# Macaron block with RWKV attention on one core: first sequence up to its projections and last one behind them by halves of the tokens

## The chip, the cores and the metric

The kernel runs on one core of a Trainium2 chip. The metric is the device time of one execution in microseconds (us). The kernel before has a median of 196.46 us over 3 runs (195.55 to 196.58).

## What is computed

The input `x` is 8 sequences of 512 tokens with 256 channels, in float32. Three stages follow one another, each added to its input. Cut to what matters:

```python
x = x + 0.5 * ffn(layernorm(x), W_ffn)
x = x + attn(layernorm(x), ...)
x = x + 0.5 * ffn(layernorm(x), W_ffn)

def ffn(x, w):                  # ternary weight
    scale = max(mean(abs(w)), 1e-5)
    return x @ (clip(round(w / scale), -1, 1) * scale).T

def attn(x, ...):
    xm = x * time_mix + shift_by_one_token(x) * (1 - time_mix)
    k, v, r = xm @ Wk.T, xm @ Wv.T, xm @ Wr.T
    k = exp(min(k, 60)); kv = k * v
    decay, first_w = exp(-exp(time_decay)), exp(time_first)
    wkv = first_w * kv + scan_before(decay, kv)          # running sums along the tokens
    wk  = 1e-16 + first_w * k + scan_before(decay, k)
    return (sigmoid(r) * (wkv / wk)) @ Wo.T
```

## The kernel before, in words

A sequence `b` (0 to 7) is 4 blocks of 128 tokens (`j`); a half `h` is two of them. With channels on the partitions it is two chunks of 128 channels (`m`), each 128x512. Every sequence passes these steps, and each engine runs its own hand-ordered list of calls in which the sequences overlap:

- `ffn_first` (PE, L1167): the first ternary product, from `XT` (x turned, loaded so), one half of the tokens a call, into a token bank (banks 2 and 3). The mean and variance of x come from `stats` (DVE, L761 and L766), and GpSimd makes `rstd` of it (L312, a power). `residual(1, b, h)` (DVE, L827) adds.
- The second layernorm: sums of squares on ACT (L446), `rstd` and `shift` on GpSimd, `normalize` on ACT (L459). For sequence 0 alone DVE takes the statistics of X1 (`first_stats`, `first_variance`) and shares the normalising (`first_normalize`, L784).
- `turn(2, b)` (PE, L1158) transposes into the banks 0 and 1; `scale_mix` (ACT, L468) and `token_mix` (DVE, L839) make `XM`, the mix with the token before.
- `project` (PE, L1219): k, v and r, 128x512 a call, into a ring of four banks (4 to 7). The table PROJECTIONS says which bank.
- k: `clamp_k`, `exp_k`, `first_k` (ACT); `k_state` (DVE scan, L854), `denominator` (GpSimd, L325), `guess` (ACT, a first guess `Y0` of 1/WK by an exponential), `times_guess` (GpSimd, SS, L333), `square` (ACT). v: `key_value`, `v_state` (DVE scan, L859), `numerator` (L868). r: `tanh_r` (ACT), `gate` (DVE, L874).
- `numerator_times_guess` (GpSimd, L339), `linear` (DVE, L881) and `rwkv` (DVE, L888) finish the quotient in `WV`.
- `output_product` (PE, L1202), `residual(2, b, h)` (DVE, L831).
- The third layernorm, `turn(3, b)`, `high_half` (ACT) and `low_half` (DVE, L893) splitting the turned values in two float16 parts, `ffn_last` (PE, L1189), `residual(3, b, h)` (DVE, L811), `store` (the SP queue). For the last sequence the product is made of the turned X2 itself in float32 (`copy_turned` L523, `ffn_last` L1179), and `rstd` enters only in the last `residual` (L807), so that statistics and product run side by side.

The order of the work is written out by hand in each engine's list; waits are on semaphores. `warm_up` issues dummy matmuls (L1107) on PE: 7 at the start, 3 while the ternary weight is made, 3 while it is centred, 8 ahead of the first turn, 3 ahead of the first projection, 10 behind the last projection and 5 ahead of `turn(3, 6)`. The head is the stretch up to the first projection, the tail what lies behind the last one.

## Time and profile before

| What | Value |
|---|---|
| median of 3 runs | 196.46 us (195.55 to 196.58) |
| the profiled execution's own time | 196.48 us |
| its span, first to last instruction | 194.5 us |
| PE busy | 184.0 us, 95% |
| DVE busy | 169.4 us, 87% |
| ACT busy | 133.0 us, 68% |
| GpSimd (POOL) busy | 108.1 us, 56% |
| first projection starts | 21.98 us |
| last projection ends, by the chain | 173.02 us |

The profile is of one execution. Busy shares are averages over the span: head, middle and tail have different limits, so each is read from its own stretch. A matmul on float32 data appears as two records or more for each call in the code, and PE's busy time holds the dummy matmuls too. Times in the text are from the start of the span.

### The profile page before, as it was taken

How to read it: one execution, taken by the hardware profiler on the slowest of the kernel's cores; microseconds unless marked ns; L12 is line 12 of the kernel's file. 1: busy time of each engine (PE TensorE's matmuls, PEld its weight loads, DVE VectorE, ACT ScalarE, POOL GpSimd, SP SyncE). 2: the span in 40 equal slices, each digit the busy share in tenths (PEclk: the TensorE clock that was granted, in tenths of full speed). 3: DMA queues.
4: the chain of work that ended last, by engine and by line, in shares of the span. 5: the costliest groups of instructions: out<-in, count | busy, mean ns of one | idle time of the engine just before them, and what ended most of it. 6: DMA issues, size and time to landing. Idle time of an engine off the chain costs nothing. (4 is left out here: it accounts for less than half of the span.)

```text
span 194.5 us, 2876 instructions
## 1 busy us (share of the span) xinstructions
PE 184.0 (95%) x747; PEld 116.4 (60%) x747; DVE 169.4 (87%) x384; ACT 133.0 (68%) x318; POOL 108.1 (56%) x121
## 2 busy tenths in 40 slices
PE   7978999999999999999999899999998999998892
PEld 2465545645868486658757475766644745646771
DVE  2847869979999899999999999999989999988773
ACT  4002396697579988697959849899799698486220
POOL 2232233963894528965893559736971974595020
PEclk9999999999999999999999999999999999999999
DMA  5996330140033300011002000101002001011123
GB/s 171 384 413 273 109 109 3 56 160 2 0 96 120 110 5 0 0 55 55 3 0 108 2 0 3 54 2 54 0 31 77 2 3 54 4 51 54 57 95 121
DMA packets 5487, 14.07 MB, mean 72 GB/s; under 512 B 736, under 2 KB 736, under 8 KB 5472
## 3 DMA queue, kind: packets, MB, share of 16 engines
q1 hardware_dynamic: 5472, 13.90, 20.0%
q8 instruction: 6, 0.10, 0.2%
q14 instruction: 9, 0.07, 0.1%
HBM read 9.70 MB, written 4.19 MB: 71 GB/s over the span
## 5 line engine op out<-in xcount | busy, mean ns | idle before, releaser
L459 ACT ACTIVATE Z<-X,shift,rstd 128x256 f32<-128x256 f32 x58 | 30.9, 594 | 19.0 <-DVE shift L781 13.4
L325 POOL TENSOR_TENSOR WK<-FK,SK 128x512 f32<-128x512 f32 x16 | 22.2, 1401 | 34.6 <-ACT FK L489 15.3
L1202 PE MATMUL bank<-w_o,WV 128*128 128x256 f32 x128 | 30.2, 382 | 2.4 <-DVE WV L888 1.7
L1167 PE MATMUL bank<-centred,XT 128*128 128x256 f32 x128 | 30.8, 391 | 1.0 <-DVE X L827 1.0
L1219 PE MATMUL bank<-XM,w_v 128*128 128x512 f32 x64 | 29.9, 592 | 0.0
L1219 PE MATMUL bank<-XM,w_r 128*128 128x512 f32 x64 | 29.8, 592 | 0.0
L1219 PE MATMUL bank<-XM,w_k 128*128 128x512 f32 x64 | 29.6, 596 | 0.0
L1202 PEld LDWEIGHTS bank<-w_o,WV 128*128 128x128 f32 x128 | 23.7, 190 | 9.9 <-issue 6.8
L1167 PEld LDWEIGHTS bank<-centred,XT 128*128 128x128 f32 x128 | 24.8, 198 | 6.9 <-issue 1.9
L312 POOL TENSOR_TENSOR rstd<-var_eps,half_power 128x4 f32<-128x4 f32 x24 | 26.1, 1086 | 3.6 <-POOL var_eps L306 1.9
L446 ACT ACTIVATE squares<-X,minus_mean 128x256 f32<-128x256 f32 x56 | 27.8, 501 | 0.1
L333 POOL TENSOR_TENSOR SS<-WK,Y 128x512 f32<-128x512 f32 x16 | 22.1, 1388 | 3.9 <-ACT Y L503 3.9
L339 POOL TENSOR_TENSOR WV<-WV,Y 128x512 f32<-128x512 f32 x16 | 22.1, 1384 | 3.1 <-DVE WV L874 3.1
L859 DVE TENSOR_TENSOR_SCAN SV<-decay_rows,KV 128x512 f32<-128x512 f32 x16 | 21.3, 1332 | 0.1
L854 DVE TENSOR_TENSOR_SCAN SK<-decay_rows,EK 128x512 f32<-128x512 f32 x16 | 19.8, 1245 | 0.3 <-ACT EK L482 0.3
L1219 PEld LDWEIGHTS bank<-XM,w_r 128*128 128x128 f32 x64 | 11.8, 190 | 12.1 <-issue 12.0
L1219 PEld LDWEIGHTS bank<-XM,w_k 128*128 128x128 f32 x64 | 11.8, 190 | 12.1 <-issue 11.9
L1219 PEld LDWEIGHTS bank<-XM,w_v 128*128 128x128 f32 x64 | 11.8, 190 | 11.7 <-issue 11.5
L1158 PEld LDWEIGHTS bank<-ident,Z 128*128 128x128 f32 x120 | 13.8, 141 | 5.1 <-issue 2.9
L827 DVE SCALAR_TENSOR_TENSOR X<-bank,rstd,X 128x256 f32<-128x256 f32 x32 | 13.8, 479 | 3.5 <-PE bank L1167 2.9
L1158 PE MATMUL bank<-ident,Z 128*128 128x128 f32 x120 | 15.9, 275 | 0.7 <-DVE Z L784 0.7
L503 ACT ACTIVATE Y<-WK 128x512 f32<-128x512 int32 x16 | 10.1, 630 | 6.6 <-POOL WK L325 6.6
(77 smaller groups left out, 297.0 us busy)
## 6 DMA issues: line engine op xcount, KB each, us to landing
XT<-x_turned SPq DMA_DIRECT2D x8, 512.0 KB, 3.8
X<-x SPq DMA_DIRECT2D x8, 512.0 KB, 4.7
out<-X SPq DMA_DIRECT2D x16, 256.0 KB, 2.0
w_f<-ffn_t SPq DMA_DIRECT2D x1, 256.0 KB, 2.7
w_k<-wk_t SPq DMA_DIRECT2D x1, 256.0 KB, 5.4
w_v<-wv_t SPq DMA_DIRECT2D x1, 256.0 KB, 6.4
...
```

Of the source, the lines that this page charges most:

```text
L312: nc.gpsimd.tensor_tensor(rstd[n][:, p], var_eps[n][:, p], half_power[:, :], ALU.pow).then_inc(rstd_ready[n], 1)
L325: nc.gpsimd.tensor_tensor(WK[:, p, m], FK[:, p, m], SK[:, p, m, 0:T], ALU.add).then_inc(wk_ready[m], 1)
L333: nc.gpsimd.tensor_tensor(SS[:, p, m], WK[:, p, m], Y0[:, p, m], ALU.mult).then_inc(s_ready[m], 1)
L339: nc.gpsimd.tensor_tensor(WV[:, p, m], WV[:, p, m], Y0[:, p, m], ALU.mult).then_inc(guessed_ready[m], 1)
L446: nc.scalar.activation(squares[n][:, j], XS[n - 1][:, b % depth[n - 1], j], ACT.Square, bias=minus_mean[n][:, p, j:j + 1], accum_out=squar ...
L459: nc.scalar.activation((Z2 if n == 2 else Z3)[:, j], XS[n - 1][:, b % depth[n - 1], j], ACT.Identity, bias=shift[n][:, p, j:j + 1], scale= ...
L854: nc.vector.tensor_tensor_scan(SK[:, b % 2, m, 1:T + 1], decay_rows[:, m], EK[:, b % 2, m], 0.0, ALU.mult, ALU.add).then_inc(k_state_ready ...
L859: nc.vector.tensor_tensor_scan(SV[:, b % 2, m, 1:T + 1], decay_rows[:, m], KV[:, b % 2, m], 0.0, ALU.mult, ALU.add).then_inc(v_state_ready ...
L1158: last = nc.tensor.transpose(turned[m][:, j * P:(j + 1) * P], rows[:, m * P:(m + 1) * P], ident[:, :])
L1167: last = nc.tensor.matmul(token_bank(1, b, h)[:, (j % 2) * C:(j % 2 + 1) * C], XT[:, b % NT, m, j * P:(j + 1) * P], centred[:, m], start=m ...
L1202: last = nc.tensor.matmul(token_bank(2, b, h)[:, (j % 2) * C:(j % 2 + 1) * C], WV[:, b % 2, m, j * P:(j + 1) * P], w_o[:, m], start=m == 0 ...
L1219: last = nc.tensor.matmul(ring_bank(b, kind, m)[:, :], w[:, c, m * P:(m + 1) * P], XM[:, b % 2, c], start=c == 0, stop=c == CH - 1)
```

## The change

What it does:

- SP queue: `load(0)` (x) is issued ahead of `load_turned(0)`. Some stores change places.
- Dummies: 5 instead of 3 behind the scale's product, 9 instead of 8 ahead of the first turn, none ahead of the first projection; in the tail none behind the last projection, 9 instead of 5 ahead of `turn(3, 6)`. In all 33 calls instead of 39.
- Head: sequence 0's statistics, rstd, residual, second statistics, normalising, turn, mix and the k and v projections go by halves of the tokens. The bank `turned[h]` then holds both channel chunks of one half. At the border between the halves one column is mixed by an instruction of its own.
- Tail: sequence 7's r projections, tanh, gate, product with the guess, linear and rwkv go by halves; the product with the guess moves from GpSimd to DVE. `output_product(7, 0)` waits for the first halves alone; the last turn, its copies, the last statistics and the last rstd go by halves.
- The orders of all engines' lists are new in the middle as well, and the bank tables with them.

The diff, cut (the semaphores, the bank tables and the reordered middles of the lists are left out):

```diff
-WARM_START, WARM_TERNARY, WARM_CENTRED = 7, 3, 3
-WARM_TURN, WARM_PROJECT, WARM_DRAIN, WARM_LAST_TURN = 8, 3, 10, 5
+WARM_START, WARM_TERNARY, WARM_CENTRED = 7, 5, 3
+WARM_TURN, WARM_LAST_TURN = 9, 9
...
             sp.dma_start(w_f[:, :, :], ffn_t).then_inc(ffn_loaded, 16)
             sp.dma_start(vecs[:, :, :], vectors).then_inc(vectors_loaded, 16)
+            load(0)
             load_turned(0)
-            load(0)
             sp.dma_start(w_k[:, :, :], wk_t).then_inc(w_loaded["k"], 16)
...
+            def half_inverse_std(n, b, h):
+
+                p = b % 2
+                half = slice(2 * h, 2 * h + 2)
+                var_sem, rstd_sem = (var_ready[n], rstd_ready[n]) if h else (half_var_ready[n], half_rstd_ready[n])
+                if n == 1:
+                    pool.wait_ge(mean_ready, 2 * (h + 1))
+                    nc.gpsimd.tensor_scalar(var_eps[1][:, p, half], mean_var[:, p, half, 1], inverse_scale_2[:, :],
+                                            eps_scaled[:, :], ALU.mult, ALU.add).then_inc(var_sem, 1)
+                elif n == 2:
+                    pool.wait_ge(first_mean_ready, 2 * (h + 1))
+                    nc.gpsimd.tensor_scalar(var_eps[2][:, p, half], first_mean_var[:, half, 1], 1.0, LN_EPS, ALU.mult,
+                                            ALU.add).then_inc(var_sem, 1)
+                else:
+                    pool.wait_ge(last_mean_ready, 2 * (h + 1))
+                    nc.gpsimd.tensor_scalar(var_eps[3][:, p, half], last_mean_var[:, half, 1], inverse_scale_2[:, :],
+                                            eps_scaled[:, :], ALU.mult, ALU.add).then_inc(var_sem, 1)
+                    for i in range(2):
+                        pool.wait_ge(z_ready[3][i], 2 * (b - 1))
+                pool.wait_ge(var_sem, b + 1 if h else 1)
+                nc.gpsimd.tensor_tensor(rstd[n][:, p, half], var_eps[n][:, p, half], half_power[:, half],
+                                        ALU.pow).then_inc(rstd_sem, 1)
...
+            def first_normalize(h):
+
+                act.wait_ge(first_shift_ready, h + 1)
+                j = 2 * h
+                nc.scalar.activation(Z2[:, j], X1[:, 0, j], ACT.Identity, bias=shift[2][:, 0, j:j + 1],
+                                     scale=rstd[2][:, 0, j:j + 1]).then_inc(z_ready[2][h], 1)
+
+            def first_scale_mix(m, h):
+                act.wait_ge(turned_ready[2] if h else half_turned_ready[2], 1)
+                nc.scalar.activation(XM[:, 0, m, columns(h)], turned[h][:, columns(m)], ACT.Identity,
+                                     scale=mix[:, m:m + 1]).then_inc((scaled_ready if h else half_scaled_ready)[m], 1)
 
...
+            first_normalize(0)
+            first_scale_mix(1, 0)
+            first_scale_mix(0, 0)
+            first_normalize(1)
+            first_scale_mix(0, 1)
+            first_scale_mix(1, 1)
...
+            def first_token_mix(m, h):
+                dve.wait_ge(dve_consts, 3 + CH + 1)
+
+                for chunk in range(CH):
+                    dve.wait_ge((scaled_ready if h else half_scaled_ready)[chunk], 1)
+                if h:
+
+                    nc.vector.scalar_tensor_tensor(XM[:, 0, m, T // 2:T // 2 + 1],
+                                                   turned[0][:, (m + 1) * T // 2 - 1:(m + 1) * T // 2],
+                                                   mix_rest[:, m:m + 1], XM[:, 0, m, T // 2:T // 2 + 1], ALU.mult,
+                                                   ALU.add).then_inc(edge_mixed_ready[m], 1)
+                lo, hi = h * T // 2 + 1, (h + 1) * T // 2
+                nc.vector.scalar_tensor_tensor(XM[:, 0, m, lo:hi], turned[h][:, m * T // 2:(m + 1) * T // 2 - 1],
+                                               mix_rest[:, m:m + 1], XM[:, 0, m, lo:hi], ALU.mult,
+                                               ALU.add).then_inc((mixed_ready if h else half_mixed_ready)[m], 1)
+
...
+            def last_gate(m, h):
+                dve.wait_ge(*((tanh_ready[m], SEQS) if h else (half_tanh_ready[m], 1)))
+                dve.wait_ge(wv_ready[m], SEQS)
+                rows = WV[:, LAST % 2, m, columns(h)]
+                nc.vector.scalar_tensor_tensor(rows, ring_bank(LAST, f"r{h}", m)[:, columns(h)], -1.0, rows, ALU.add,
+                                               ALU.mult).then_inc((gated_ready if h else half_gated_ready)[m], 1)
+
+            def last_times_guess(m, h):
+                dve.wait_ge(guess_ready[m], SEQS)
+                dve.wait_ge(*((gated_ready[m], SEQS) if h else (half_gated_ready[m], 1)))
+                rows = WV[:, LAST % 2, m, columns(h)]
+                nc.vector.tensor_tensor(rows, rows, Y0[:, LAST % 2, m, columns(h)],
+                                        ALU.mult).then_inc((guessed_ready if h else half_guessed_ready)[m], 1)
+
+            def last_linear(m, h):
+                dve.wait_ge(*((guessed_ready[m], SEQS) if h else (half_guessed_ready[m], 1)))
+                dve.wait_ge(s_ready[m], SEQS)
+                rows = WV[:, LAST % 2, m, columns(h)]
+                nc.vector.scalar_tensor_tensor(rows, SS[:, LAST % 2, m, columns(h)], -RC["root"], rows, ALU.add,
+                                               ALU.mult).then_inc((linear_ready if h else half_linear_ready)[m], 1)
+
+            def last_rwkv(m, h):
+                dve.wait_ge(square_ready[m], SEQS)
+                dve.wait_ge(*((linear_ready[m], SEQS) if h else (half_linear_ready[m], 1)))
+                rows = WV[:, LAST % 2, m, columns(h)]
+                nc.vector.scalar_tensor_tensor(rows, QQ[:, LAST % 2, m, columns(h)], RC["rest"], rows, ALU.add,
+                                               ALU.mult).then_inc((rwkv_ready if h else half_rwkv_ready)[m], 1)
+
...
-            stats(0)
+            first_stats(0)
+            centre()
+            first_stats(1)
             spread_decay()
+            residual(1, 0, 0)
+            first_x1_stats(0)
             residual(1, 0, 1)
-            residual(1, 0, 0)
-            first_stats(1)
-            first_stats(0)
-            first_variance()
+            first_x1_stats(1)
+            first_shift(0)
+            first_normalize(0)
+            first_shift(1)
             first_normalize(1)
+            first_token_mix(0, 0)
+            first_token_mix(1, 0)
             stats(1)
-            token_mix(0, 1)
-            token_mix(0, 0)
+            first_token_mix(0, 1)
+            first_token_mix(1, 1)
...
+            last_gate(0, 0)
             low_half(5, 1)
+            low_half(5, 0)
+            last_times_guess(0, 0)
             numerator(7, 1)
-            low_half(5, 0)
-            gate(7, 1)
+            last_gate(1, 0)
+            residual(3, 5, 1)
+            last_gate(1, 1)
+            last_linear(0, 0)
+            last_gate(0, 1)
             residual(3, 5, 0)
-            linear(7, 0)
-            linear(7, 1)
-            rwkv(7, 0)
-            rwkv(7, 1)
-            residual(3, 5, 1)
+            last_times_guess(1, 0)
+            last_rwkv(0, 0)
+            last_linear(1, 0)
+            last_times_guess(1, 1)
+            last_rwkv(1, 0)
+            last_times_guess(0, 1)
+            last_linear(1, 1)
+            last_linear(0, 1)
+            last_rwkv(1, 1)
+            last_rwkv(0, 1)
+            low_half(6, 1)
+            residual(2, 7, 0)
             low_half(6, 0)
             residual(2, 7, 1)
-            low_half(6, 1)
-            residual(2, 7, 0)
+            residual(3, 6, 1)
             last_stats(0)
-            residual(3, 6, 1)
+            residual(3, 6, 0)
             last_stats(1)
-            last_variance()
-            residual(3, 6, 0)
+            residual(3, 7, 0)
             residual(3, 7, 1)
-            residual(3, 7, 0)
 
...
+            def first_turn(h):
+                pe.wait_ge(z_ready[2][h], 2)
+                for j in (2 * h, 2 * h + 1):
+                    for m in range(CH):
+                        last = nc.tensor.transpose(turned[h][:, (2 * m + j % 2) * P:(2 * m + j % 2 + 1) * P],
+                                                   Z2[:, j, m * P:(m + 1) * P], ident[:, :])
+                last.then_inc(turned_ready[2] if h else half_turned_ready[2], 1)
+
+            def last_turn(h):
+
+                pe.wait_ge(low_ready[h], LAST)
+                for j in (2 * h, 2 * h + 1):
+                    pe.wait_ge(x_ready[2][h], 2 * LAST + j % 2 + 1)
+                    for m in range(CH):
+                        last = nc.tensor.transpose(turned[h][:, (2 * m + j % 2) * P:(2 * m + j % 2 + 1) * P],
+                                                   X2[:, LAST % N2, j, m * P:(m + 1) * P], ident[:, :])
+                last.then_inc(turned_ready[3] if h else half_turned_ready[3], 1)
...
             def ffn_last(b, h):
                 token_bank_free(3, b, h)
                 if b == LAST:
-                    pe.wait_ge(copied_ready[0], 1)
-                    pe.wait_ge(copied_ready[1], 1)
...
+            def first_project(kind, m, h):
+                if h == 0:
+                    ring_bank_free(0, kind, m)
+                    pe.wait_ge(w_loaded[kind], 16)
+                for c in range(CH):
+                    pe.wait_ge((mixed_ready if h else half_mixed_ready)[c], 1)
+                for c in range(CH):
+                    last = nc.tensor.matmul(ring_bank(0, kind, m)[:, columns(h)], weights[kind][:, c, m * P:(m + 1) * P],
+                                            XM[:, 0, c, columns(h)], start=c == 0, stop=c == CH - 1)
+                if h:
+                    last.then_inc(projected[kind][m], 1)
+
+            def last_project(m, h):
+                ring_bank_free(LAST, f"r{h}", m)
+                for c in range(CH):
+                    pe.wait_ge(mixed_ready[c], SEQS)
+                for c in range(CH):
+                    last = nc.tensor.matmul(ring_bank(LAST, f"r{h}", m)[:, columns(h)], w_r[:, c, m * P:(m + 1) * P],
+                                            XM[:, LAST % 2, c, columns(h)], start=c == 0, stop=c == CH - 1)
+                last.then_inc(projected["r"][m] if h else half_r_ready[m], 1)
 
             ffn_first(0, 0)
             ffn_first(0, 1)
+            warm_up(WARM_TURN, ring[3])
+            first_turn(0)
             ffn_first(1, 0)
-            warm_up(WARM_TURN, ring[3])
-            turn(2, 0, halves=(1, 0))
+            first_turn(1)
+            first_project("k", 0, 0)
             ffn_first(1, 1)
-            warm_up(WARM_PROJECT, ring[3])
-            project(0, "k", 0)
-            project(0, "v", 0)
-            project(0, "k", 1)
-            project(0, "v", 1)
+            first_project("k", 0, 1)
+            first_project("k", 1, 0)
+            first_project("v", 0, 0)
+            first_project("v", 1, 0)
+            first_project("k", 1, 1)
+            first_project("v", 0, 1)
+            first_project("v", 1, 1)
+            project(0, "r", 1)
             project(0, "r", 0)
...
+            last_project(0, 0)
             output_product(6, 0)
-            output_product(6, 1)
-            project(7, "r", 1)
-            warm_up_drain(WARM_DRAIN, "k", 1)
+            turn(3, 5, halves=(1, 0))
+            last_project(1, 0)
+            last_project(0, 1)
+            last_project(1, 1)
+            ffn_last(5, 1)
             ffn_last(5, 0)
-            ffn_last(5, 1)
-            warm_up_drain(WARM_LAST_TURN, "k", 1)
-            turn(3, 6, halves=(1, 0))
+            warm_up_drain(WARM_LAST_TURN, "r0", 0)
+            turn(3, 6)
+            output_product(7, 0)
             output_product(7, 1)
-            output_product(7, 0)
+            last_turn(0)
             ffn_last(6, 1)
-            turn(3, 7, halves=(1, 0))
             ffn_last(6, 0)
+            last_turn(1)
+            ffn_last(7, 0)
             ffn_last(7, 1)
-            ffn_last(7, 0)
 
 
```

The order of the instructions, at three places. TensorE (PE) from the ternary weight to the first projection; bank2 and bank3 hold the products of the two halves of the tokens, bank0 and bank1 the turned tokens. Before:

```order
L1107 MATMUL bank7<-warm 128x512 x3
L1118 MATMUL bank3<-ternary,ones_half 128x256 x2
L1107 MATMUL bank7<-warm 128x512 x3
L1167 MATMUL bank2<-centred,XT 128x256 x4
L1167 MATMUL bank3<-centred,XT 128x256 x8
L1107 MATMUL bank7<-warm 128x512 x8
```

and in the changed kernel:

```order
L1237 MATMUL bank7<-warm 128x512 x5
L1248 MATMUL bank3<-ternary,ones_half 128x256 x2
L1237 MATMUL bank7<-warm 128x512 x3
L1311 MATMUL bank2<-centred,XT 128x256 x4
L1311 MATMUL bank3<-centred,XT 128x256 x4
L1237 MATMUL bank7<-warm 128x512 x9
L1290 MATMUL bank0<-ident,Z2 128x128 x4
L1311 MATMUL bank2<-centred,XT 128x256 x4
L1290 MATMUL bank1<-ident,Z2 128x128 x4
L1382 MATMUL bank4<-XM,w_k 128x256 x2
L1311 MATMUL bank3<-centred,XT 128x256 x4
L1382 MATMUL bank4<-XM,w_k 128x256 x2
```

Sequence 1's first half of `ffn_first` moved from ahead of the first turn to between its halves, and the second half to between the first two pieces of the k projection.

VectorE (DVE) in the tail, from the last gate of sequence 7 to the first `low_half` behind its last `rwkv`, in the changed kernel (WV is the numerator, SS and QQ the products with the guess, X3 a `residual(3, 5, h)`):

```order
L968 SCALAR_TENSOR_TENSOR WV<-bank,WV 128x256
L881 SCALAR_TENSOR_TENSOR X<-bank,half_scale,X 128x512
L975 TENSOR_TENSOR WV<-WV,Y 128x256
L989 SCALAR_TENSOR_TENSOR WV<-QQ,WV 128x256
L982 SCALAR_TENSOR_TENSOR WV<-SS,WV 128x256
L975 TENSOR_TENSOR WV<-WV,Y 128x256
L989 SCALAR_TENSOR_TENSOR WV<-QQ,WV 128x256
L975 TENSOR_TENSOR WV<-WV,Y 128x256
L982 SCALAR_TENSOR_TENSOR WV<-SS,WV 128x256 x2
L989 SCALAR_TENSOR_TENSOR WV<-QQ,WV 128x256 x2
L1008 TENSOR_TENSOR z_low<-bank,z_high 128x512
```

and the same place before:

```order
L874 SCALAR_TENSOR_TENSOR WV<-bank,WV 128x512
L811 SCALAR_TENSOR_TENSOR X<-bank,half_scale,X 128x512
L881 SCALAR_TENSOR_TENSOR WV<-SS,WV 128x512 x2
L888 SCALAR_TENSOR_TENSOR WV<-QQ,WV 128x512 x2
L811 SCALAR_TENSOR_TENSOR X<-bank,half_scale,X 128x512
L893 TENSOR_TENSOR z_low<-bank,z_high 128x512
```

The gates are four instructions of 256 columns, of which the first row is the last. Both `residual(3, 5, h)` stand ahead of the last `rwkv` now, where one stood behind it; the L975 products stood on GpSimd.

## Rows read from the trace of the kernel before

**Rows 1.** The page: busy time, share of the span and instructions of each engine.

```profile
PE 184.0 (95%) x747; PEld 116.4 (60%) x747; DVE 169.4 (87%) x384; ACT 133.0 (68%) x318; POOL 108.1 (56%) x121
```

**Rows 2.** Busy time by stretch: us, PE, PEld, DVE, ACT, POOL, clock, DMA.

```profile
60.00:100.00 40.00, 40.00 (x170) 26.78 (x169) 38.66 (x90) 33.27 (x88) 24.86 (x29) 1.00 0.12 41
...
140.00:160.00 20.00, 19.35 (x71) 10.94 (x70) 18.73 (x32) 18.12 (x43) 13.12 (x12) 1.00 0.08 27
160.00:173.00 13.00, 12.97 (x51) 7.80 (x50) 12.20 (x22) 8.62 (x19) 8.09 (x8) 1.00 0.11 40
173.00:180.60 7.60, 6.04 (x41) 3.74 (x38) 7.03 (x11) 5.83 (x16) 4.75 (x5) 1.00 0.10 36
```

**Rows 3.** The chain that ended last: start us, us, what.

```profile
180.59 3.69 PE bank L1202 x16
184.28 0.87 PE bank L1189 x8
185.16 0.89 PE bank L1158 x8
...
187.30 3.71 PE bank L1179 x16
```

**Rows 4.** Timeline of the head: start us, us, engine, line, operation.

```profile
4.77 1.44 PE L1107 MATMUL bank<-warm 128*128 128x512 f16 x3
...
6.47 0.61 PE L1118 MATMUL bank<-ternary,ones_half 128*128 128x256 f16 x2 [0.26 <-DVE ternary L741]
...
8.15 4.83 PE L1167 MATMUL bank<-centred,XT 128*128 128x256 f32 x16
...
13.01 0.48 DVE L827 SCALAR_TENSOR_TENSOR X<-bank,rstd,X 128x256 f32<-128x256 f32 x1 [2.57 <-PE bank L1167]
...
15.79 1.89 PE L1107 MATMUL bank<-warm 128*128 128x512 f16 x8
16.07 0.38 DVE L776 BATCH_NORM_AGGREGATE first_mean_var<-first_bn 128x2 f32<-128x6 f32 x4
...
16.82 1.01 POOL L312 TENSOR_TENSOR rstd<-var_eps,half_power 128x4 f32<-128x4 f32 x1
...
18.06 1.09 ACT L459 ACTIVATE Z<-X,shift,rstd 128x256 f32<-128x256 f32 x2 [13.43 <-DVE shift L781]
...
18.41 1.24 PE L1158 MATMUL bank<-ident,Z 128*128 128x128 f32 x8 [0.72 <-DVE Z L784]
...
19.68 1.27 ACT L468 ACTIVATE XM<-bank,vecs 128x512 f32<-128x512 f32 x2 [0.53 <-PE bank L1158]
...
20.48 1.41 DVE L839 SCALAR_TENSOR_TENSOR XM<-bank,mix_rest,XM 128x511 f32<-128x511 f32 x2
...
21.98 1.95 PE L1219 MATMUL bank<-XM,w_k 128*128 128x512 f32 x4
```

**Rows 5.** DMA issues at 2.1 us: KB each, us from issue to landing.

```profile
XT<-x_turned SPq DMA_DIRECT2D x1, 512.0 KB, 4.1
X<-x SPq DMA_DIRECT2D x1, 512.0 KB, 5.2
```

**Rows 6.** Timeline of the tail, DVE and GpSimd.

```profile
164.42 1.21 DVE L859 TENSOR_TENSOR_SCAN SV<-decay_rows,KV 128x512 f32<-128x512 f32 x1
...
171.34 0.43 DVE L831 SCALAR_TENSOR_TENSOR X<-bank,X 128x256 f32<-128x256 f32 x1 [0.80 <-PE bank L1202]
...
172.04 1.69 DVE L859 TENSOR_TENSOR_SCAN SV<-decay_rows,KV 128x512 f32<-128x512 f32 x1
...
172.60 2.19 POOL L333 TENSOR_TENSOR SS<-WK,Y 128x512 f32<-128x512 f32 x1
...
177.78 1.46 DVE L881 SCALAR_TENSOR_TENSOR WV<-SS,WV 128x512 f32<-128x512 f32 x2
...
179.16 1.28 DVE L888 SCALAR_TENSOR_TENSOR WV<-QQ,WV 128x512 f32<-128x512 f32 x2
```

**Rows 7.** The page: the GpSimd product of line 333.

```profile
L333 POOL TENSOR_TENSOR SS<-WK,Y 128x512 f32<-128x512 f32 x16 | 22.1, 1388 | 3.9 <-ACT Y L503 3.9
```

748 lines of the change are left out of this document (386 added, 362 removed), and 29 rows, old and new, of tables (PRODUCTS, PROJECTIONS).

## The prediction

> **What bounds the kernel now.** The page comes first: PE is busy 95% of the span, DVE 87% [rows 1]. The share is an average, so the table by stretch is next [rows 2]. From 60 to 100 us PE has no idle time, and from 160 to 173 us 0.03 us of 13: the middle is PE's, and nothing there gets shorter unless PE starts earlier. DVE is close behind it: idle for 1.34 us of the 40, 1.27 us from 140 to 160, 0.80 us from 160 to 173. In the stretch behind the last projection it is the other way round: from 173.0 to 180.6 us PE is busy for 6.04 us, dummies among it, while DVE works 7.03 of 7.60 us. So the head is a chain through all engines, the middle PE, and the tail DVE, up to 180.59 us, when the last `output_product` starts; from there the chain [rows 3] is PE: 3.69 (output), 0.87 (ffn_last), 0.89 (turn), a copy on ACT, and 3.71 us for the last products, to 191.0 us.
>
> The timeline of the head [rows 4] shows the chain: both halves of the first product from 8.15 to 12.98 us, the residual at 13.01, statistics to 16.45, rstd at 16.82 to 17.83, the turn at 18.41, scale at 19.68, mix at 20.48 to 21.9, the first projection at 21.98. Half of it is handing over, with PE filling in dummies.
>
> A price for PE's speed: 16 matmul records of the first product take 4.83 us, the 8 dummies at 15.79 only 1.89, so 0.24 each, and the 3 at 4.77 take 1.44, so 0.48 each. Between starts that is 0.43 and 0.215 us, the 1.2 and the 2.4 GHz level. With n slow ones, 0.43n + 0.215(16 - n) = 4.83 gives n about 6.5: the rate doubles near 10.8 us.
>
> **The change part by part: the head.** PE reaches the column sum of the ternary weight at 6.47 us, behind a gap of 0.26. Two more dummies at 0.43 us make that 6.9: 0.43 us late. Three dummies follow as before, so the first product starts at 8.15 + 0.43 = 8.6 us instead of 8.15. Waiting for one chunk of the centred weight gives nothing, since the dummies end later than it.
>
> If the rate again doubles at 10.8 us, the first half (8 records: 5 slow, 3 fast, 2.8 us) is done at 11.4. The first residual no longer waits for the second half: 11.45 instead of 13.01, so -1.55 us. DVE then does residual and statistics of half 0, 1.8 us (half of 13.01 to 16.45 with its waits), and those of half 1, to 15.05 us. GpSimd needs from 16.45 to 17.83 = 1.4 us for variance and power before; half 0's are ready at 13.25 + 1.4 = 14.65, so behind DVE's own second half. Half 1's follow at 15.05 + 1.4 = 16.45; GpSimd's two more pairs for the first statistics (from 7.4 and from 9.3 us) end by 10.7 and hold up nobody. Shift and normalising (17.83 to 18.41 before, 0.58, plus ACT's Z of 0.55 [rows 4]) put the first half turn at 15.9 us: 2.5 us earlier. Half a turn is 0.5 us (8 records 1.24), two half scales on ACT 1.0 (two full ones 1.27; a half not above a full 0.64, not below half of it: 0.65 to 1.27), two half mixes on DVE 0.75 (two full ones 1.41). The mix of half 0 is done at 18.1 us; PE has meanwhile done `ffn_first(1, 0)` (1.7 us) and turns half 1 to 18.6. The first half projection starts at 18.6, `ffn_first(1, 1)` follows to 21.2, and the mix of half 1 (two half scales to 19.6, DVE held by `stats(1)` to 20.0, two border columns and two halves 1.0) is ready at 21.0. PE is then at 21.2 us with all of the old head and 0.86 us of projections done, where before it had none at 21.98. Gain 21.98 - 20.34 = **1.6 us**.
>
> The swapped loads: x_turned landed 4.1 us, x 5.2 us after issue [rows 5], at about 5.7 and 7.3 us. Exchanged, x is there for the half statistics at 6.4 and x_turned at 7.3, with 1.3 us to spare before 8.6. Zero; if that cover were gone, it would count one for one.
>
> **The middle.** The same real work on PE, in another order. I carry the 1.6 us through at no loss, because DVE's idle time there (1.3 to 1.9 us per 40) does not shrink when everything moves together. An order that waits once more would cost what such waits cost now: PE lost 0.65 us of the 20 from 140 to 160 [rows 2]. That is the unknown: 0 to +1, and as much below nothing, since the present gap could vanish too.
>
> **The tail up to the output product.** Before it, DVE ran two gates, two linear and two rwkv of 0.64 us (two take 1.28 [rows 6]): 3.8. Now it runs, before the first half of the output product may start, four gates, three products with the guess, two linear and two rwkv of 256 columns. The nearest row of that width is 0.43 us, 0.35 from start to start: 11 x 0.36 = 4.0. One `residual(3, 5)`, 0.7 us, moves ahead as well. Together +0.9 us. Against it: DVE waited 0.57 us in this stretch and 0.80 at 171.34 us; and two GpSimd products disappear. Where both engines ran, a scan took 1.69 us instead of 1.21, and GpSimd's product 2.19 instead of its mean of 1.39 [rows 6, 7]; one such overlap less is -0.5. I take +0.2 (bounds: +0.9 if no wait goes, -0.9 if all go).
>
> The Trainium skill, page "VectorE: DVE Perf Modes", section on the TRN2 errata, speaks against the halves: every instruction pays a fixed latency and one should tile at 512 elements or more; by the formula it gives for a float32 add, (N + 151)/0.96 ns, ten more instructions in the tail would be an estimated +1.6 us. The row agrees in kind (0.64 for 512, 0.43 for 256), with 0.1 us a split from start to start, so the sum goes by the row. The page "SBUF — State Buffer", section "SBUF: two separate sides", says that a DVE instruction with two SBUF inputs and a GpSimd one that reads SBUF lock each other out; 1.69 against 1.21 agrees, and it is why taking products off GpSimd is worth something to DVE.
>
> **The tail behind it.** S is the start of `output_product(7, 0)`. It lasts 1.85 us; the other halves' five instructions take 5 x 0.35 = 1.75, so `output_product(7, 1)` follows without a gap to S + 3.7. DVE: low half 0.6, residual 0.75, low half 0.6, to S + 3.75. Then PE: half turn 0.45, `ffn_last(6)` 1.75, half turn 0.45, products 3.45 to S + 9.95, the copies beside `ffn_last(6)`. Before: 191.01 - 180.59 = 10.42. So **-0.4 us**, the copy's wait. The ten dummies taken out stood where PE waited anyway: nothing.
>
> **Sum.** 196.48 - 1.6 + 0.2 - 0.4 = **194.7 us**. The profiled execution (196.48) stands at the median (196.46), so no correction.
>
> **Rivals.**
> (a) *The clock rises earlier.* The two dummies close one of PE's gaps ahead of 8 us. If the rate is full when the first product starts, half 0 takes 1.7 us from about 8.2 and ends at 9.9 instead of 11.4, and everything behind it moves by 1.5: 193.2 us. For it: only one short gap is left. Against: PE had been nearly busy since 1.3 us at the low rate and stayed slow to 10.8. The Trainium skill, "TensorE: Matmul & The Clock Gate", part 1, says that the gate opens on activity, not on a count of matmuls; that would favour this case.
> (b) *DVE takes over.* The head's gain does not reach the tail, because DVE, idle for only 0.80 us from 160 to 173, gains less than PE, and the extra 0.9 us counts in full; or GpSimd's `times_guess(7, 1)`, now queued behind `inverse_std(3, 6)`, which waits for ACT's squares and these for `residual(2, 6, 0)`, holds up `square(7, 1)` and with it the `rwkv` of chunk 1: 196.48 - 0.7 + 0.9 - 0.4 = 196.3 us.
> (c) *Slower: the clock falls in the tail.* No dummies stand behind the last projection any more, and `ffn_last(5)` waits for two low halves that stand behind gates in DVE's list, some 1.5 us of idle PE or more. If PE drops to 1.2 GHz there and stays so up to the end of the output product, the turn and that product (0.9 + 3.7 us) double, 4.6 us: about 199 us; it decides from the point where the idle time before `ffn_last(5)` brings the level down. Against it: the 1.56 us without PE work that the stretch from 173.0 to 180.6 us already has [rows 2] did not.
> (d) *Slower: the new middle waits more*, by several gaps like those of 140 to 160, over 3 us in all: 198 us.
>
> **Chances.** Forecast 0.44 (193.9 to 195.4), (a) 0.23, (b) 0.24, (c) 0.05, (d) 0.04. A difference under 0.5% (1 us) can't be told from none. Faster is forecast and (a), 0.67; same (b), 0.24; slower (c) and (d), 0.09. The range, 193.0 to 196.7, holds all but the outer end of (a), (c) and (d).
>
> **What would show it.** In the changed profile: first residual near 11.5 us (a: 10), first half turn near 16, first projection near 18.6, and PE without idle from there. The output product's start near 179.2, PE's last end near 189.1. Wrong would be: a first residual at 13, PE idle over 1 us in 22 to 160, DVE reaching the last scan no earlier than now (b), or records of 0.43 us spacing behind 171 us (c).

## The result, and the profile after

| | before | after |
|---|---|---|
| median, same chip (4 runs each) | 196.0 us (194.96 to 196.58) | 190.11 us (190.06 to 190.26) |
| profiled execution's own time / span | 196.48 / 194.5 us | 190.1 / 188.0 us |
| PE, DVE busy | 184.0, 169.4 us | 179.8, 169.0 us |

The changed kernel is faster: ratio 0.972, 95% interval 0.969 to 0.976. The forecast, 194.7 us, had the sign and missed the size; 190.1 lies below its range. The scatter is smaller too: 0.2 us instead of 1.6. Ratios here and below count the fast runs of each kernel alone, those within 1.5% of its fastest.

The kernel before is itself faster in most later runs: 35 of 48 lie at 194.66 to 195.85 us, and the medians of the three groups are 195.01, 194.98 and 195.64 us. The profiled execution of 196.48 us, from which the forecast starts, belongs to the slower quarter. Against the later medians the change is worth 4.9 to 5.5 us, while the two profiled executions are 6.5 us of span apart.

The page of the changed kernel, first part, to be read against [rows 1]:

```profile
PE 179.8 (96%) x765; PEld 118.8 (63%) x765; DVE 169.0 (90%) x399; ACT 133.6 (71%) x324; POOL 106.7 (57%) x125
```

DVE has the same busy time in 15 more instructions, and PE lost 4.2 us of busy time: dummies, and a first product at full rate. The head, in PE's timeline (start us, us, engine, line, operation, idle time before and what ended it):

```profile
4.55 1.24 PE L1237 MATMUL bank<-warm 128*128 128x512 f16 x5
6.25 0.39 PE L1248 MATMUL bank<-ternary,ones_half 128*128 128x256 f16 x2 [0.46 <-DVE ternary L798]
6.48 0.81 PE L1237 MATMUL bank<-warm 128*128 128x512 f16 x3
7.65 3.69 PE L1311 MATMUL bank<-centred,XT 128*128 128x256 f32 x16 [0.35 <-DMA XT<-x_turned]
11.17 2.11 PE L1237 MATMUL bank<-warm 128*128 128x512 f16 x9
14.20 0.66 PE L1290 MATMUL bank<-ident,Z 128*128 128x128 f32 x4 [0.92 <-ACT Z L492]
14.70 1.89 PE L1311 MATMUL bank<-centred,XT 128*128 128x256 f32 x8
16.43 0.60 PE L1290 MATMUL bank<-ident,Z 128*128 128x128 f32 x4
16.86 1.09 PE L1382 MATMUL bank<-XM,w_k 128*128 128x256 f32 x4
17.79 1.89 PE L1311 MATMUL bank<-centred,XT 128*128 128x256 f32 x8
19.60 0.67 PE L1382 MATMUL bank<-XM,w_k 128*128 128x256 f32 x2
```

And DVE's first residual, from its timeline:

```profile
9.65 0.48 DVE L900 SCALAR_TENSOR_TENSOR X<-bank,rstd,X 128x256 f32<-128x256 f32 x1
```

Against [rows 4] the 16 records of the first product take 3.69 us, not 4.83: 0.215 from start to start all through. The five dummies ahead of it take 1.24 us, so they run at that spacing too: here the rate was full before the first of them began, and the two that were added did not bring it about. The first residual is at 9.65 (13.01 before), the first turn at 14.20 (18.41). At 19.60 PE has done 0.86 us of projections, so its projections stand as if they had begun at 18.74: 3.24 us ahead of the old 21.98.

The table by stretch (us, PE, PEld, DVE, ACT, POOL, granted clock, DMA), for the middle from that point to the end of the last projection, and for the tail up to the last `output_product`:

```profile
18.74:168.62 149.88, 149.23 (x609) 97.37 (x607) 140.90 (x306) 120.76 (x293) 94.62 (x98) 1.00 0.13 43
...
168.62:174.48 5.86, 5.06 (x33) 3.30 (x34) 5.76 (x15) 5.85 (x16) 2.88 (x5) 1.00 0.25 91
```

The same table of the kernel before, for the same two pieces of work:

```profile
21.98:173.02 151.04, 149.22 (x586) 93.53 (x586) 140.96 (x300) 120.87 (x292) 95.26 (x98) 1.00 0.13 43
...
173.02:180.59 7.57, 6.02 (x39) 3.73 (x38) 7.00 (x11) 5.80 (x16) 4.74 (x5) 1.00 0.10 36
```

PE is idle for 0.65 us of the middle instead of 1.82, with the same busy time. The tail up to the output product takes 5.86 us instead of 7.57. Behind it, in the chain that ended last (start us, us, what), against [rows 3]:

```profile
174.48 3.69 PE bank L1349 x16
178.18 0.44 PE bank L1300 x4
178.62 1.75 PE bank L1333 x16
180.36 0.44 PE bank L1300 x4
180.80 3.47 PE bank L1323 x16
```

To PE's end at 184.27 us that is 9.79 us, where it was 10.42. So 6.5 us of span are head -3.24, middle -1.16, tail up to the output product -1.71, output product to PE's end -0.63, and +0.24 behind it.

### The profile page after: what moved, and what is told of

It reads as the page before. It is cut to its first block, busy times and chain, and to the rows that moved or that the text cites. A ratio compares the mean times of both kernels' runs of the same rounds, so it can differ in the third digit from the quotient of the medians.

```text
span 188.0 us, 2955 instructions
## 1 busy us (share of the span) xinstructions
PE 179.8 (96%) x765; PEld 118.8 (63%) x765; DVE 169.0 (90%) x399; ACT 133.6 (71%) x324; POOL 106.7 (57%) x125
## 4 chain that ended last, share of the span: by engine, by line
PE 58%; DVE 22%; POOL 6%; issue 6%; ACT 3%; DMA 3%; SPq 1%; DVEq 1%; POOLq 0%; ACTq 0%
PE bank L1371 26%; PE bank L1349 12%; PE bank L1311 7%; PE bank L1333 6%; PE bank L1282 4%; DVE X L900 3%; DMA XT<-x_turned 3%; DVE SV L946 3%; DVE bn L820 2%; POOL WV L366 2%; DVE WV L955 2%; PE bank L1323 2%; DVE SK L941 2%; DVE KV L934 2%; DVE X L904 1%
## 5 line engine op out<-in xcount | busy, mean ns | idle before, releaser
L484 ACT ACTIVATE Z<-X,shift,rstd 128x256 f32<-128x256 f32 x56 | 29.6, 592 | 7.4 <-POOL shift L320 7.4
L1371 PE MATMUL bank<-XM,w_k 128*128 128x512 f32 x56 | 26.2, 596 | 0.0
L1371 PE MATMUL bank<-XM,w_v 128*128 128x512 f32 x56 | 26.2, 592 | 0.0
L1371 PE MATMUL bank<-XM,w_r 128*128 128x512 f32 x56 | 26.0, 592 | 0.0
L316 POOL TENSOR_TENSOR rstd<-var_eps,half_power 128x4 f32<-128x4 f32 x21 | 21.7, 1032 | 3.3 <-POOL var_eps L310 1.9
L366 POOL TENSOR_TENSOR WV<-WV,Y 128x512 f32<-128x512 f32 x14 | 19.3, 1394 | 0.3 <-DVE WV L961 0.3
L1371 PEld LDWEIGHTS bank<-XM,w_r 128*128 128x128 f32 x56 | 10.2, 190 | 10.2 <-issue 10.0
L1371 PEld LDWEIGHTS bank<-XM,w_v 128*128 128x128 f32 x56 | 10.4, 190 | 9.8 <-issue 9.6
L1371 PEld LDWEIGHTS bank<-XM,w_k 128*128 128x128 f32 x56 | 10.2, 190 | 9.9 <-issue 9.8
L310 POOL TENSOR_SCALAR var_eps<-square_sum 128x4 f32<-128x4 f32 x14 | 6.0, 425 | 16.1 <-ACT squares L474 15.8
```

The lines of the kernel that those rows point to most:

```text
L316: nc.gpsimd.tensor_tensor(rstd[n][:, p], var_eps[n][:, p], half_power[:, :], ALU.pow).then_inc(rstd_ready[n], 1)
L366: nc.gpsimd.tensor_tensor(WV[:, p, m], WV[:, p, m], Y0[:, p, m], ALU.mult).then_inc(guessed_ready[m], 1)
L484: nc.scalar.activation((Z2 if n == 2 else Z3)[:, j], XS[n - 1][:, b % depth[n - 1], j], ACT.Identity, bias=shift[n][:, p, j:j + 1], scale= ...
L1371: last = nc.tensor.matmul(ring_bank(b, kind, m)[:, :], weights[kind][:, c, m * P:(m + 1) * P], XM[:, b % 2, c], start=c == 0, stop=c == CH ...
```

## The experiments

Twelve kernels. "Whole" means as in the kernel before. Times are medians, with the range of the runs. The ratios refer to the kernel before on the same chip, with medians of 195.01, 194.98 and 195.64 us in the three groups. The changed kernel itself has only the four runs of the result (190.11 us), so differences from it are across groups: since the three medians of the kernel before differ by 0.66 us, a difference under 0.7 us is not told from none by the times alone.

**The head alone undone.**

```diff
-            half_inverse_std(1, 0, 0)
-            half_inverse_std(1, 0, 1)
...
+            inverse_std(1, 0)
...
-            first_normalize(0)
-            first_scale_mix(1, 0)
...
+            normalize(2, 0, 0)
+            scale_mix(0, 1)
```

> The changed kernel with sequence 0's head done whole as before (five dummies, x loaded first and the new order behind it kept; 8 and 3 dummies ahead of the turn and the projection as before). Theory A (the halves carry the head): the first residual waits for both halves again and the turn for all statistics, so the first projection falls back by the 1.6 us that I had worked out, at either clock level: about 191.8 us. Rival B (the head's gain is the clock's earlier rise and nothing else): the first product still runs at full rate from 7.7 us and the time stays within 0.5 us of 190.1. Rival C (the halves are worth more, all of the 3.2 us by which the head got shorter): 193.3 us.

191.03 us (190.95 to 191.21), 0.92 more than the changed kernel, between theory A and rival B. The first projection starts at 20.64 instead of the equivalent of 18.74, 1.90 us later. Of this 0.29 is no effect of the halves, since the first product itself started at 7.94 instead of 7.65 us; counted from that start it is 12.70 us against 11.09, so the halves shorten the head by 1.61. Half of the 1.90 reaches the end. PE's timeline shows where the first part is lost. With the head whole, a k projection and a later r projection:

```profile
35.34 3.60 PE L1358 MATMUL bank<-XM,w_k 128*128 128x512 f32 x8
...
48.25 1.88 PE L1358 MATMUL bank<-XM,w_r 128*128 128x512 f32 x4
```

The same two in the changed kernel:

```profile
33.48 3.63 PE L1371 MATMUL bank<-XM,w_k 128*128 128x512 f32 x8
...
46.86 1.88 PE L1371 MATMUL bank<-XM,w_r 128*128 128x512 f32 x4
```

The lead is 1.86 us at the first and 1.39 at the second, and 1.36 at the last output product but one. The 0.47 us go around the first `output_product`, in waits so short that the overlap of matmul records hides them (the table by stretch shows no idle time there). What is earlier on PE there meets work on DVE that is not earlier by as much. Its two `rwkv` ahead of that product, first with the head whole, then in the changed kernel, are only 1.38 us apart:

```profile
42.18 1.29 DVE L995 SCALAR_TENSOR_TENSOR WV<-QQ,WV 128x512 f32<-128x512 f32 x2
```

```profile
40.80 1.29 DVE L1003 SCALAR_TENSOR_TENSOR WV<-QQ,WV 128x512 f32<-128x512 f32 x2
```

The tail keeps 1.35 of the lead (output product at 174.48 against 175.83) and the span 1.0.

**Dummies: three in the changed kernel, five in the one before.**

```diff
-WARM_START, WARM_TERNARY, WARM_CENTRED = 7, 5, 3
+WARM_START, WARM_TERNARY, WARM_CENTRED = 7, 3, 3
```

> The changed kernel with 3 instead of 5 dummies behind the scale's product. Theory A (the two dummies bring the clock's rise forward): dummies and first product run at 0.43 us a record again up to about 7.4 or 10.8 us; the first half is 0.5 to 1.5 us later, and the times of single runs scatter by 1 us or more as those of the kernel before: 190.5 to 191.6 us. Rival B (the clock rises where it likes, the dummies only fill): the times are those of the changed kernel, 190.1 us.

190.78 us (190.15 to 191.67), within theory A's range. The profiled execution is the slowest, 191.67 us. Its timeline:

```profile
4.79 1.44 PE L1237 MATMUL bank<-warm 128*128 128x512 f16 x3
...
8.47 4.67 PE L1311 MATMUL bank<-centred,XT 128*128 128x256 f32 x16
...
16.00 0.66 PE L1290 MATMUL bank<-ident,Z 128*128 128x128 f32 x4 [0.92 <-ACT Z L492]
```

and DVE's first residual in it:

```profile
11.45 0.48 DVE L900 SCALAR_TENSOR_TENSOR X<-bank,rstd,X 128x256 f32<-128x256 f32 x1 [0.99 <-PE bank L1311]
```

This execution meets the forecast's condition, a first product that is still slow for its first records, and it meets the forecast's numbers: a first residual at 11.45 us (forecast 11.45), a first half turn at 16.00 (15.9) and projections that stand as if begun at 20.53 (20.34). Against the changed kernel's own profile everything is later by the same amount, 1.79 us at the projections and 1.77 at the last output product (176.25 against 174.48), and 1.7 of span. So a delay that all engines share reaches the end almost whole, unlike the 1.90 us of the head's halves.

The opposite edit, five in the kernel before:

> The kernel before with 5 instead of 3 dummies there, nothing else. Theory A: the rate is full before the first product starts, which then takes 3.7 instead of 4.8 us, and the kernel gains about 1.1 to 1.5 us: 194.5 to 195.0 us, with less scatter. Rival B: no gain, or 0.4 us lost to the dummies: 196.0 to 196.5 us.

195.27 us (194.86 to 196.22) against 195.01 (ratio 0.9995, 0.996 to 1.003): no difference in the median, and theory A's gain of 1.1 to 1.5 us is not there. Its timeline:

```profile
4.90 2.29 PE L1107 MATMUL bank<-warm 128*128 128x512 f16 x5
...
8.40 3.72 PE L1167 MATMUL bank<-centred,XT 128*128 128x256 f32 x16 [0.20 <-DVE centred L746]
```

Its first projection starts at 21.16 instead of 21.98. Over all profiles: with five dummies (ten kernels) the first product always takes 3.69 to 3.72 us, the 2.4 GHz spacing; with three it took 4.83 and 4.67 in two (the kernel before and this one) and 3.69 in two (the next two below). The instant at which the rate doubles varies between executions with three, from 4.7 us to near 10.5, and with five it falls ahead of the product. By these rows, as an estimate, two more dummies cost up to 0.43 us where the rate rises early and save 1 us where it rises late. The times agree: of 48 runs of the kernel before, 8 lie at 196.0 to 196.5 us with a mean granted clock of 0.999 or 1.000, and of the ten with five dummies none does. Ten runs and four profiles are too few to show that the dummies do it. Five more of the 48, at 196.3 to 197.0 us, have a mean granted clock of 0.991, and so has the slowest of the ten, 196.22 us: this part of the scatter is another one and stays.

**The order alone: every half undone, three dummies, turned x first.**

```diff
-            load(0)
             load_turned(0)
+            load(0)
...
-            (7, "k", 1, 3), (7, "k", 0, 0), (7, "v", 0, 2), (7, "v", 1, 1), (7, "r0", 0, 3), (7, "r0", 1, 0),
-            (7, "r1", 0, 2), (7, "r1", 1, 1),
+            (7, "k", 1, 3), (7, "k", 0, 0), (7, "v", 0, 2), (7, "v", 1, 1), (7, "r", 0, 3), (7, "r", 1, 0),
```

> The changed kernel with head, quotient and last turn whole as before, three dummies and turned x loaded first: of the change only the new order of the engines' lists and the dummies ahead of the turns are left. Theory A (the halves carry the change; the order gives about 1.2 us, the PE gaps it closed): about 194 us, and slow behind the quotient if PE's gap there lets the clock fall, up to 197. Rival B (the order carries it): 191 to 192 us.

196.25 us (194.39 to 198.37), ratio 1.002 (0.999 to 1.006; it counts seven of the ten runs, with a median of 195.91): the new order without the halves gains nothing. Its table by stretch has a better middle, 0.64 us of idle PE:

```profile
20.46:169.78 149.32, 148.68 (x585) 93.21 (x584) 139.78 (x301) 119.95 (x290) 93.48 (x96) 1.00 0.13 43
```

but the tail behind it is longer, 8.54 us instead of 7.57:

```profile
178.32 3.69 PE L1326 MATMUL bank<-w_o,WV 128*128 128x256 f32 x16 [2.47 <-DVE WV L992]
```

The order pulls `turn(3, 6)` and the high halves ahead, and PE then waits 2.47 us for the quotient of sequence 7. The profiled execution, 194.41 us with a mean granted clock of 1.00, kept the full rate. Of the seven runs that are counted, three have 1.00 and lie at 194.39 to 195.91 us, and four have 0.991 and lie at 195.72 to 196.59, so in the median the order loses by the clock about what it gains; where in those runs the clock fell was not profiled.

**The head alone done, in the kernel before** (half functions and x first, three dummies, old order otherwise).

```diff
-            load_turned(0)
             load(0)
+            load_turned(0)
...
-            inverse_std(1, 0)
-            inverse_std(2, 0)
+            half_inverse_std(1, 0, 0)
+            half_inverse_std(1, 0, 1)
+            half_inverse_std(2, 0, 0)
+            half_inverse_std(2, 0, 1)
```

> The kernel before with the head by halves and x loaded first, its old order and three dummies behind that. Theory A (old order and old tail hand on a head that is 1.6 to 1.9 us shorter): 193.3 us against 195.0. Rival B (the old order loses it: DVE and the gaps of the middle stay where they were, as the new order gave back half of it): 194.0 to 195.0 us.

193.89 us (193.72 to 195.15) against 194.98, ratio 0.995 (0.992 to 0.998): 1.1 us, like the 0.9 of the first experiment, and between theory A and rival B. Its profile, with the first product at full rate, can be laid beside the one with five dummies: projections as if from 18.94 instead of 21.16 us, 2.22 earlier, of which 1.61 are left at the last output product (178.04 against 179.65). The old order loses a part of the lead too.

**The quotient of sequence 7 whole, its product back on GpSimd.**

```diff
-            last_project(0, 0)
+            project(7, "r", 0)
...
-            last_gate(0, 0)
+            gate(7, 0)
...
+            numerator_times_guess(7, 0)
             inverse_std(3, 6)
             times_guess(7, 1)
+            numerator_times_guess(7, 1)
```

> The changed kernel with sequence 7's r projections, tanh, gate, linear and rwkv whole, and the product with the guess on GpSimd, as before; the last turn stays in halves. Theory A (the halved quotient and the product on DVE shortened the stretch up to the last output product by 1.7 us): about 191.8 us. Rival B (that stretch got shorter because the new order has the work of sequence 6 out of DVE's way earlier): within 0.5 us of 190.1. My forecast (the halves cost DVE 0.2 us net): 189.9 us.

193.82 us (192.13 to 195.28), 3.7 more than the changed kernel, and more than theory A said. The profiled execution is the slowest of the ten, 195.28 us with a mean granted clock of 0.982; seven others have 0.988 to 0.991 (193.60 to 194.88 us) and two 0.997 (192.13 and 193.20). DVE and GpSimd in its timeline:

```profile
173.47 1.11 DVE L1002 SCALAR_TENSOR_TENSOR WV<-QQ,WV 128x512 f32<-128x512 f32 x1
175.74 0.69 DVE L995 SCALAR_TENSOR_TENSOR WV<-SS,WV 128x512 f32<-128x512 f32 x1 [1.16 <-POOL WV L365]
176.53 0.69 DVE L1002 SCALAR_TENSOR_TENSOR WV<-QQ,WV 128x512 f32<-128x512 f32 x1
```

```profile
172.23 1.80 POOL L359 TENSOR_TENSOR SS<-WK,Y 128x512 f32<-128x512 f32 x1
173.99 1.71 POOL L365 TENSOR_TENSOR WV<-WV,Y 128x512 f32<-128x512 f32 x1
```

DVE waits 1.16 us for chunk 1's product, which is queued on GpSimd behind SS. And PE pays twice:

```profile
177.37 6.63 PE L1335 MATMUL bank<-w_o,WV 128*128 128x256 f32 x16 [2.49 <-DVE WV L1002]
```

In the table by stretch the granted clock (the number behind POOL's) goes to a half:

```profile
175.00:177.30 2.30, 0.00 (x0) 0.00 (x0) 1.46 (x3) 1.01 (x2) 0.70 (x1) 0.83 0.05 19
177.30:180.60 3.30, 3.23 (x8) 2.63 (x9) 0.53 (x1) 0.00 (x0) 0.00 (x0) 0.50 0.02 5
```

The output product runs at the 1.2 GHz level to past 180.6 us (the stretch from 180.6 to 184 still has 0.60). That is rival (c), in a kernel where the halves are undone.

**The same with twelve dummies ahead of that product.**

```diff
             warm_up_drain(WARM_LAST_TURN, "r", 0)
...
+            warm_up_drain(12, "r", 0)
             output_product(7, 0)
```

> The changed kernel with sequence 7's quotient whole and on GpSimd, and 12 dummies between the turn of sequence 6 and the last output product, where PE stood idle for 2.49 us and fell to the half rate in the run before. Theory A (two costs: the later output product, 2.7 us, and the fallen clock, the rest): full rate to the end and 192.6 to 192.9 us, without scatter. Rival B (the fall has nothing to do with that gap): still 3.6 us for 8 records of the output product and 193.8 us.

192.90 us (192.4 to 193.52), with the product at full rate:

```profile
175.86 2.75 PE L1226 MATMUL bank<-warm 128*128 128x512 f16 x12
178.51 3.69 PE L1335 MATMUL bank<-w_o,WV 128*128 128x256 f32 x16
```

So the gap ahead of the product is what lets the clock fall there, as theory A said. Of the 3.7 us the fallen clock is 0.9 in the median, and the later quotient 2.8. The stretch from the last projection to the output product is 8.55 us here, against 5.86.

**Is it the halving, or GpSimd's part taken over by DVE?** Whole, with the product on DVE and twelve dummies:

```diff
-            last_times_guess(0, 0)
+            whole_times_guess(0)
```

> The changed kernel with the quotient whole and the product with the guess, whole too, on DVE; 12 dummies ahead of the output product. Theory B (the place of the product): about 6.5 us from the last projection to the output product and 190.5 to 191 us. Theory A (the halves): 8 us or more, above 192 us. If each does a part: DVE must finish all of sequence 7 (five half instructions more, 1.75 us) before the output product can start, so 7.0 us and 191.2 us.

192.82 us (192.45 to 193.28). DVE's last `rwkv` in its timeline, and PE:

```profile
175.68 0.69 DVE L1006 SCALAR_TENSOR_TENSOR WV<-QQ,WV 128x512 f32<-128x512 f32 x1
...
177.15 1.03 PE L1341 MATMUL bank<-w_o,WV 128*128 128x256 f32 x4
```

The last `rwkv` ends near 176.4 us, 7.8 behind the last projection at 168.6; but the twelve dummies end only at 177.1, so the filling itself holds PE up by some 0.6 us: in the run with the quotient whole on GpSimd the product started 0.15 us behind the end of the last `rwkv`, at 177.37 against 177.22. Without it the stretch would be 7.9 us and the time some 192.2, an estimate; that is near theory A. Halves, with all four products on GpSimd:

```diff
-            last_times_guess(0, 0)
...
+            last_half_times_guess(0, 0)
             inverse_std(3, 6)
             times_guess(7, 1)
+            last_half_times_guess(1, 0)
```

> The changed kernel with the quotient in halves, but all four half products with the guess on GpSimd, and 4 dummies ahead of the last output product against a falling clock. From the last projection's end to that product it was 5.86 us (changed) and 8.55 (whole, on GpSimd). Theory A (the halves do it): about 6 us, the time within 0.5 us of 190.1. Theory B (taking the product off GpSimd does it, which there is queued behind rstd and the last product SS): 7.5 us or more, about 192 us.

191.22 us (190.8 to 191.48). The stretch is 7.1 us, between the two theories again. The first half `rwkv` in DVE's timeline of the changed kernel:

```profile
172.92 0.41 DVE L989 SCALAR_TENSOR_TENSOR WV<-QQ,WV 128x256 f32<-128x256 f32 x1
```

The same instruction here, and the next, for which DVE waits again:

```profile
173.07 0.76 DVE L1000 SCALAR_TENSOR_TENSOR WV<-QQ,WV 128x256 f32<-128x256 f32 x1
174.45 0.93 DVE L993 SCALAR_TENSOR_TENSOR WV<-SS,WV 128x256 f32<-128x256 f32 x1 [0.62 <-POOL WV L372]
```

0.76 us beside GpSimd, 0.41 without. Only the two second halves on GpSimd:

```diff
-            last_times_guess(1, 1)
...
-            last_times_guess(0, 1)
```

> The changed kernel with the products with the guess of the second halves alone on GpSimd, behind its last SS; DVE keeps those of the first halves. DVE loses two instructions of 0.35 us ahead of the last rwkv. Theory A (DVE's work sets the tail): up to 0.35 us at each of the two output products, 189.6 us. Rival (both engines read SBUF there and lock each other out, as the scan of 1.69 instead of 1.21 us showed, or GpSimd's product comes too late): 190.1 us or up to 1 us slower.

191.24 us (190.62 to 192.63): worse than all on DVE, by 1.1 us in the median, though DVE has less to do. Two of its six runs, 192.52 and 192.63 us, have a mean granted clock of 0.989 and 0.990; the other four, one of them the profiled (190.78 us), have 0.997 to 1.000 and are 0.5 to 1.6 us above the changed kernel. DVE in its timeline:

```profile
172.93 0.95 DVE L997 SCALAR_TENSOR_TENSOR WV<-QQ,WV 128x256 f32<-128x256 f32 x1
173.80 0.94 DVE L990 SCALAR_TENSOR_TENSOR WV<-SS,WV 128x256 f32<-128x256 f32 x1
```

Two half instructions of 0.41 last 0.95 and 0.94 beside GpSimd's two, and the output product starts at 175.41 behind 1.56 us of idle PE, 6.79 us behind the last projection. So from the last projection to the output product: whole 8.55, whole on DVE 7.9 (without the filling), halves on GpSimd 7.1, halves on DVE 5.86 us. The move to DVE is worth 0.6 to 1.2 us, the halving 1.4 to 2.0, both together 2.69.

**The last turn, copies and statistics whole.**

```diff
-            last_turn(0)
             ffn_last(6, 1)
+            turn(3, 7)
             ffn_last(6, 0)
-            last_turn(1)
```

> The changed kernel with the last turn, its copies, the last statistics and the last rstd whole. Theory A (the halves save the copy's wait, as the 9.79 us from the output product's start to PE's end against 10.42 before): 0.6 us more, 190.7 us. Rival B (the last rstd or the stores close the kernel, not PE): within 0.2 us of 190.1 us.

191.11 us (190.92 to 192.19), 1.0 more, so theory A, with more than its 0.6. Its last product waits for the copy:

```profile
181.50 3.69 PE L1327 MATMUL bank<-centred,Z 128*128 128x256 f32 x16 [0.39 <-ACT Z L574]
```

It starts 6.7 us behind the output product's start (174.80), in the changed kernel 6.32 (180.80, by the chain). Behind it the last `residual` starts at 185.14 instead of 184.29 us.

**One try at a better kernel: the small vectors loaded behind x and turned x**, since PE waits 0.35 us for turned x.

```diff
-            sp.dma_start(vecs[:, :, :], vectors).then_inc(vectors_loaded, 16)
             load(0)
             load_turned(0)
+            sp.dma_start(vecs[:, :, :], vectors).then_inc(vectors_loaded, 16)
```

> The changed kernel with the small load of the vectors issued behind x and x_turned, so that both start 0.43 us earlier. In its profile the first product waits for x_turned until 7.56 us (0.35 us on PE) and starts at 7.65, with the first centred chunk ready at about 7.5. Theory A (that load holds the head up): the first product up to 0.15 us earlier, 189.9 to 190.1 us, not to be told from none. Rival (the vectors, later, hold up decay on ACT and DVE's spreading of it, which stands ahead of the first residual): slower by up to 0.5 us.

190.10 us (189.95 to 190.38): the same as the changed kernel, as theory A allowed. None of the twelve beats it.

**Do the parts add up?** To undo the quotient costs 2.8 and, with the clock, 0.9 more; the last turn 1.0, the halves of the head 0.9, the dummies 0.7: 6.3 us, from 190.1 to 196.4. The order alone has 196.25, or 195.91 in the runs that the ratio counts. So the sum closes on that kernel, and not on the kernel before, which has 195.0 in most of these runs: with everything undone but the order one is left about 1 us behind it.

## Why the prediction was wrong

**What bounds the kernel** held: head a chain, middle PE, tail DVE. All four places where the time went are the ones named; three of the sizes were wrong, in the same direction. The miss of 4.6 us is 1.6 in the head, 1.2 in the middle and 1.9 in the tail up to the output product, with 0.2 behind it either way. It has two steps that failed, the clock at the start and the costing of that tail.

**The head, -1.6: it was -3.24, because of the clock.** The step that failed is "if the rate again doubles at 10.8 us". One execution had shown that instant, and it was taken as fixed. With five dummies it lies ahead of the first product in every profile. That is rival (a), with its 1.5 us, though not by its reason in this execution, where the rate was full ahead of the added dummies; that both profiled executions fell as they did, the one before late and this one early, is in part luck: a first residual near 10 (9.65 seen) and the turn 1.5 us ahead of 15.9 (14.20). Given its condition, the chain was priced well, as the profile with three dummies shows: first residual 11.45 us as forecast, turn at 16.00 against 15.9, projections as if from 20.53 against 20.34. (The recorded 6.5 slow records come from 3.44 us for sixteen at the full rate, which take 3.69; with that there are 5.3, and the instant lies near 10.5 and not 10.8.) The 3.24 are the sum of -0.82 (five dummies in the kernel before), -0.52 (x first and the centring moved, the head whole) and -1.90 (halves). Counted from the start of the first product, which alone moved by 0.50, the rate is worth 1.07, x first 0.06 and the halves 1.61. The forecast let all of it reach the end. Of the halves' 1.90 only 0.92 did, 0.54 of the rest being lost by the last projection, mostly ahead of 47 us. "At no loss" was wrong there; the lost 0.4 in the tail and behind it was only read off, not traced. Nor does the reason given, that everything moves together, fit the halves: PE moved by 1.86 us at 33 us and DVE by 1.38 at 41 us. Where everything does move together, as with three dummies, nearly nothing is lost.

**No correction for the start, 196.48:** the profiled execution stood at the median of three runs, but 1.5 us above the usual 195.0 of the later ones. Against those the forecast's terms, -1.8 in all, would have given 193.2.

**The swapped loads, zero:** nearly. PE waited 0.35 us for turned x, since with the clock up it comes to it a whole microsecond earlier than forecast; the cover of 1.3 us was gone.

**The middle, 0 (bounds 1 either way): it was -1.16.** PE's waits between 22 and 173 us in the kernel before (engine, line, waited for: us in total, times, longest us):

```profile
PE bank L1202 <- DVE WV L888: 1.0, 2, 0.6
PE bank L1202 <- issue: 0.7, 1, 0.7
```

and in the changed kernel from 19 us to the last projection:

```profile
PE bank L1349 <- DVE WV L1003: 0.6, 1, 0.6
```

Three became one. The bound below nothing named it ("the present gap could vanish too") but allowed too little for the waits ahead of 140 us, at 46 and 111 us, which the stretches chosen did not show. Without the halves of the head the order gives 1.70 (149.34 and 149.32 us against 151.04). Which exchange in the lists closed which gap was not tested.

**The tail up to the output product, +0.2 (bounds 0.9): it was -1.71.** This is the largest miss. The durations were right: halves start 0.33 to 0.35 us apart. The step that failed is the frame: the stretch was costed as DVE's list grown from 3.8 to 4.0 us plus a residual, +0.9 before waits. By the two tables DVE's work in it fell from 7.00 to 5.76 us instead, and its idle time from 0.57 to 0.10. With the quotient whole the new order alone has 7.10 us of work and 1.44 of idle time there, so neither fell by the order. What sets the length with the quotient whole is the chain gate, product on GpSimd, linear, `rwkv`, over two chunks and two engines: DVE does other work and then waits 1.16 us for GpSimd's product. Halves started the chain earlier, as DVE's timeline of the changed kernel shows, with a gate at 167.00 and its product at 168.54, where the last projection ends at 168.62:

```profile
167.00 0.42 DVE L968 SCALAR_TENSOR_TENSOR WV<-bank,WV 128x256 f32<-128x256 f32 x1
...
168.54 0.51 DVE L975 TENSOR_TENSOR WV<-WV,Y 128x256 f32<-128x256 f32 x1
```

And they let the output product start with half of the quotient. And taking GpSimd out removed both its queue and the slowing of DVE beside it, for which the forecast had taken 0.5 us. So two of the eleven half instructions counted behind the last projection lay ahead of it or across its end.

The rule cited against the halves, that one should tile at 512 elements or more ("VectorE: DVE Perf Modes" in the Trainium skill), decides nothing here: the halves cost their 0.1 us a split and gained 1.4 us or more by what they let start. The lock between DVE and GpSimd of "SBUF — State Buffer", section "SBUF: two separate sides" in the Trainium skill, agrees with the runs in kind, 0.76 to 0.95 against 0.41 us, and was weighed too lightly.

**Behind the output product, -0.4: it was -0.63**, right within 0.25 us; undone, it costs 1.0. That the ten dummies of the drain cost nothing was not tested by itself. Not foreseen: with the quotient whole PE was idle for 2.49 us ahead of the output product, and the clock fell there.

**Rivals.** (a)'s outcome happened, on top of the rest. (b) did not: the head's gain reached the tail, though less than whole. (c) is real, but not in the changed kernel: it leaves 0.64 us of idle PE ahead of the output product, and its four runs have a mean granted clock of 0.996 to 1.000. It was seen in a profile behind 2.49 us, and by the runs' mean clock it may have happened behind 1.56 us (two of six runs) and in the kernel before (5 of 48). (d) went the other way. The order alone was expected to be faster; it is not, so a part of its value exists only with the halves, and the sum of single terms hides that.
